# Pair interactions of a recommender tower: one accumulating DMA for two rounds of products, sums four rounds behind, and a weight ring of half the size

## The chip, the cores and the metric

The kernel runs on one core of one Trainium2 chip. The metric is the time of one execution on the device in microseconds (us); the number given for a kernel is the median over its runs. Beside it stands one execution that the hardware profiler recorded; every row of the trace comes from that one.

## The reference, cut to what matters

```
e = stack of 32 embeddings per row of the batch, gathered from 32 tables    # 2048 x 32 x 64
for each of the 496 pairs (i, j), i < j:                                     # field-pair interaction
    z[:, pair] = sum over the 64 columns of (e[:, i] @ w[pair]) * e[:, j]    # w: 496 x 64 x 64
h = concat(z, dense_ctx)                                                     # 2048 x (496 + 16)
h = relu(h @ W_top1 + b_top1)        # 512 -> 512
h = relu(h @ W_top2 + b_top2)        # 512 -> 256
y = h @ W_top3                       # 256 -> 1
```

Everything is float32. The 496 matrices w are some 8 MB and are used once for every tile of the batch.

## The kernel before, in words

**Tiles, units, rounds.** The batch of 2048 is cut into four tiles of 512. Fields are taken two at a time as "duos": the embeddings of two fields, transposed, fill the 128 partitions of one slot of e_t, with the 512 rows of the tile along the free axis. A unit is one step of the interaction: two concurrent matmuls of 64 rows (L334, L335) multiply the two halves of a duo by weights and write two banks of main_ps, and one VectorE instruction (L423) multiplies both banks, 128 x 1024 elements, by the embeddings of the other side into two rows of prod. A tile has 128 units; four of them in a row make a round, so a tile has 32 rounds (ROUND, ROUNDS). Rounds whose four units are all of the kinds "low" and "high" are called full (the list FULL): 2, 4, 5, 7, 8, 9, 11 to 14, 16 to 20, 22 and 24 to 31, 24 of the 32. In these the first and the second two units differ only in which half of the 64 columns they cover, so their products may be added element by element.

**Folds and sums.** The products of a round still have to be summed over the partitions. reduce_round (L338) does that on TensorE with matmuls against columns of ones (L359), eight output rows a unit into z_ps. For a full round the kernel saves half of these: GpSimd issues an accumulating DMA, a "fold" (L241 to L248), which adds the second four rows of prod onto the first four, 128 partitions x 8 KB; then reduce_round needs 8 matmul instructions instead of 16. The last PAST rounds of the last tile stay unfolded (UNFOLDED), as nothing is left to hide the DMA. The sum of round r is put behind the four units of round r + PAST, with PAST = 3; prod has room for P_SLOTS = 16 units, four rounds. VectorE waits before it writes a slot until the sum that read it is done (L412). After each eight rounds ScalarE copies z_ps to a column of z_sb (L464), and SP adds rows of the context by small DMAs (L298).

**Order of the work.** One list, EVENTS, written by order_events, gives the order of TensorE, ScalarE, GpSimd and SP alike: units, sums, z copies, the transposes of the duos of the next tile (one each two rounds, from round 23 of a tile to round 21 of the next) and the seven steps of the dense layers of the tile before, in rounds 4 to 16.

**GpSimd's queue.** GpSimd issues the 512 indirect gathers (L235; eight for a duo, 128 rows of 64 floats each) and the folds. After the last unit of each round of EVENTS it issues up to four gathers, as far as slots of emb are free, then waits for the products of the round (L245 or L264) and, in a full round, issues the fold. All DMAs issued by GpSimd go through one software queue, the page's q0.

**SP's queue.** SP loads the weights (load_weights, L273) in parts of 8 units, 512 KB, into a ring of W_SLOTS = 64 units. A part is asked for when TensorE has used the part whose place it takes (L276). At the start SP asks for one part, waits for the first duo's gathers (L282), then asks for the seven others, the rest of the indices and the weights of the dense layers. SP also sends y out (L301) once ScalarE has written it to y_sb (L479).

**Buffers that the change touches** are w_sb, prod and y_sb (L171 to L173).

Of the kernel before, what the change touches and what calls it, by code (L numbers as in the profile page):

```python
# [8 lines left out]
TILE = 512  # L9
# [58 lines left out]
ROUNDS_KT = ROUNDS // KTILES  # L68
W_SLOTS, W_PART = 64, 8
W_PARTS = W_SLOTS // W_PART  # L70
MAIN = 3
P_SLOTS = 16
PAST = 3
LAG = 4
# [5 lines left out]
FULL = [r for r in range(ROUNDS) if all(PIECES[2 * r + h][0] == "low" for h in range(2))]  # L80
DMA_FOLDS = FULL
DVE_FOLDS = []
POOL_GATHERS = 4
# [67 lines left out]
def dlrm_tower(nc, const, ids, wsrc, w1, w2, w3, b1, b2, ctx_t, tables, out):  # L151
# [4 lines left out]
    with ExitStack() as stack:  # L156
# [15 lines left out]
        prod = sb("prod", [P, 2 * P_SLOTS, TILE])  # L172
        y_sb = sb("y_sb", [1, TILE])  # L173
        z_sb = sb("z_sb", [P, KTILES, TILE])
        h1 = sb("h1", [P, HID1 // P, TILE])
        h2 = sb("h2", [P, HID2 // P, TILE])
        w1_sb = sb("w1_sb", [P, KTILES, HID1])
        w2_sb = sb("w2_sb", [P, HID1 // P, HID2])
# [18 lines left out]
        products = sem("products")  # L197
        folded = sem("folded")
        dma_folded = [sem(f"dma_folded{k}") for k in range(4)]
# [3 lines left out]
        y_out = sem("y_out")  # L203
        block = stack.enter_context(nc.Block())

        def duo_number(t, m):
# [13 lines left out]
        def _(pool):  # L220
# [19 lines left out]

            def fold(t, r):  # L241
                n = len(DMA_FOLDS) * t + DMA_FOLDS.index(r)
                s = 2 * ((NUNIT * t + ROUND * r) % P_SLOTS)

                pool.wait_ge(products, NUNIT * t + ROUND * (r + 1))  # L245
                pool.nop(nofuse=True)
                pool.dma_start(prod[:, s:s + 4, :].rearrange("p a n -> p (a n)"), prod[:, s + 4:s + 8, :].rearrange("p a n -> p (a n)"),  # L247
                               accum_op=ALU.add).then_inc(dma_folded[n % 4], 16)  # L248

            todo = [(n, k) for n in range(TILES * DUOS) for k in range(2 * SUBS)]  # L250
            seen = 0
            for kind, t, n in EVENTS:
                if kind == "duo":
                    seen = duo_number(t, n) + 1
                elif kind == "unit" and n % ROUND == ROUND - 1:
                    paced = t > 0 or n > 10 * ROUND
                    room = len([g for g in todo if g[0] < seen + ahead(g[0])])
                    for _ in range(min(room, POOL_GATHERS) if paced else room):
                        gather(*todo.pop(0))
                    if n // ROUND in DMA_FOLDS and (t, n // ROUND) not in UNFOLDED:  # L260
                        fold(t, n // ROUND)
                    elif paced:

                        pool.wait_ge(products, NUNIT * t + n + 1)  # L264
                        pool.nop(nofuse=True)
# [4 lines left out]
        def _(sp):  # L270
# [8 lines left out]

            load_weights(0)  # L280

            sp.wait_ge(gathered[0], GATHERS)  # L282
            for n in range(1, W_PARTS):
                load_weights(n)
# [5 lines left out]
            for kind, t, n in EVENTS:  # L290
# [8 lines left out]
                elif kind == "mlp" and n == MLP_STEPS - 1:  # L299
                    sp.wait_ge(evicted, EVICTED["mlp", t, n])  # L300
                    sp.dma_start(out[:, t * TILE:(t + 1) * TILE], y_sb[:, :]).then_inc(y_out, 16)  # L301
            sp.wait_ge(y_out, 16 * TILES)

        @block.tensor
        def _(pe):
# [32 lines left out]
            def reduce_round(t, r):  # L338
# [3 lines left out]
                pe.wait_ge(products, NUNIT * t + ROUND * (r + 1))  # L342
                whole = (t, r) in UNFOLDED or r not in DVE_FOLDS + DMA_FOLDS
                if not whole and r in DVE_FOLDS:
                    pe.wait_ge(folded, len(DVE_FOLDS) * t + DVE_FOLDS.index(r) + 1)
                if not whole and r in DMA_FOLDS:
                    n = len(DMA_FOLDS) * t + DMA_FOLDS.index(r)
                    pe.wait_ge(dma_folded[n % 4], 16 * (n // 4 + 1))
# [56 lines left out]
        def _(dve):  # L405
            for t in range(TILES):
                for u, (kind, m, q) in enumerate(UNITS):
# [9 lines left out]
                    else:  # L417
# [6 lines left out]
                      .then_inc(products, 1)  # L424
                    if u % ROUND == 1 and n >= ROUND and (u // ROUND - 1) % ROUNDS in DVE_FOLDS:

                        dve.wait_ge(products, n - 1)
                        s = 2 * ((n - ROUND - 1) % P_SLOTS)
                        low, high = prod[:, s:s + ROUND, :], prod[:, s + ROUND:s + 2 * ROUND, :]
                        nc.vector.tensor_tensor(low, low, high, ALU.add).then_inc(folded, 1)  # L430
            if ROUNDS - 1 in DVE_FOLDS:
                dve.wait_ge(products, NUNIT * TILES)
                s = 2 * ((NUNIT * TILES - ROUND) % P_SLOTS)
                low, high = prod[:, s:s + ROUND, :], prod[:, s + ROUND:s + 2 * ROUND, :]
                nc.vector.tensor_tensor(low, low, high, ALU.add).then_inc(folded, 1)

        @block.scalar
        def _(act):
# [27 lines left out]
            def mlp(t, n):  # L466
                if t == 0 and n == 0:
                    act.wait_ge(mlp_in, 5 * 16)
                act.wait_ge(mlp_ps, MLP_STEPS * t + n + 1)
                bank = mlp_bank(t, n)  # L470
                if n < HID1 // P:
                    ins = nc.scalar.activation(h1[:, n, :], bank[:, :], ACT.Relu, bias=b1_sb[:, n:n + 1])  # L472
# [3 lines left out]
                else:  # L476
                    if t > 0:
                        act.wait_ge(y_out, 16 * t)
                    ins = nc.scalar.activation(y_sb[:, :], bank[0:1, :], ACT.Copy)  # L479
                ins.then_inc(evicted, 1)  # L480
# [64 lines left out]
```

## Time and profile before

| | |
|---|---|
| median of 3 runs | 940.63 us (938.32 to 944.5) |
| the profiled execution | 948.82 us |
| its span, first to last instruction | 947.0 us |
| busy: TensorE, VectorE, GpSimd, ScalarE | 795.0, 595.3, 587.3, 195.8 us |
| accumulating DMAs (folds) | 93, 1 MB each |
| gathers issued by GpSimd | 512 |
| bytes moved by DMA | 150.65 MB, 159 GB/s over the span |

The busy times are unions over an engine's instructions; matmuls are pipelined, so a busy TensorE is not a TensorE at its peak. The time between the profiled execution and its span, 1.82 us, lies outside the kernel's instructions. In the page "PE" is TensorE, "DVE" VectorE, "ACT" ScalarE, "POOL" GpSimd, "SP" SyncE; "PEld" is TensorE's loading of weights into its array; L359 is line 359 of the kernel before.

### The profile page before, as it was taken

Reading aid. Unit: us, or ns where it says so; the run is one execution under the profiler, and the core shown is the slowest. Engines: PE = TensorE matmul, PEld = TensorE weight load, DVE = VectorE, ACT = ScalarE, POOL = GpSimd, SP = SyncE. Lnnn points to the kernel's source line nnn. Section 1 sums busy time; section 2 is a strip of 40 time slices with the busy share of each in tenths; the row PEclk is TensorE's granted clock in tenths of the full one; section 3 lists DMA queues with packets and bytes.
Section 4 is the critical chain, followed back from the end, with each engine's and each line's share of the span. In section 5 each row is a group of like instructions: output and inputs, shape, how many; then the busy total and the mean of one; then the engine's idle time right before and its main releaser. Section 6 shows DMA issues by size and latency. Waiting matters only on the chain.

```text
span 947.0 us, 10279 instructions
## 1 busy us (share of the span) xinstructions
PE 795.0 (84%) x3816; PEld 286.3 (30%) x3816; DVE 595.3 (63%) x512; ACT 195.8 (21%) x333; POOL 587.3 (62%) x609
## 2 busy tenths in 40 slices
PE   0444858987798899999698799999798799999999
PEld 0111322332232333333232233333232233333333
DVE  0043547876595566688496466678497366679970
ACT  1221212121221222211131212311122123120001
POOL 6756676677677567677677466677677466761100
PEclk9967979999899999999799799999799799999999
DMA  4414449988797668889797487889799368878850
GB/s 152 156 41 91 87 90 220 215 182 196 149 223 180 122 156 190 178 193 202 155 225 181 90 178 162 183 189 205 157 210 224 85 150 173 177 162 167 162 106 1
DMA packets 40329, 150.65 MB, mean 159 GB/s; under 512 B 11284, under 2 KB 11668, under 8 KB 28248
## 3 DMA queue, kind: packets, MB, share of 16 engines
q0 software_dynamic: 29776, 114.33, 61.1%
q1 hardware_dynamic: 10504, 35.67, 10.7%
q8 instruction: 31, 0.51, 0.2%
q14 instruction: 18, 0.15, 0.0%
HBM read 52.43 MB, written 0.01 MB: 55 GB/s over the span
## 4 chain that ended last, share of the span: by engine, by line
PE 53%; POOL 19%; issue 11%; DMA 9%; another core or an unknown queue 4%; DVE 4%; ACT 0%; POOLq 0%; DVEq 0%
PE main_ps L334 29%; POOL emb L235 17%; PE z_ps L359 12%; DMA prod<-prod 9%; PE x_ps L390 8%; DVE prod L423 4%; PE main_ps L390 2%; PE x_ps L314 2%; POOL prod L247 2%; PE main_ps L335 1%; DMA idx<-in_ids 0%; ACT y_sb L479 0%; POOLq L232 0%; DVEq L412 0%
## 5 line engine op out<-in xcount | busy, mean ns | idle before, releaser
L423 DVE TENSOR_TENSOR prod<-main_ps,quad_t 128x1024 f32<-128x1024 f32 x448 | 524.0, 1218 | 211.0 <-PE main_ps L335 126.0
L235 POOL DMA_INDIRECT emb<-in_tbl,idx x512 | 495.6, 968 | 202.3 <-issue 147.7
L334 PE MATMUL main_ps<-e_t,w_sb 64*128 64x512 f32 x1024 | 500.4, 625 | 89.4 <-ACT e_t L446 34.9
L335 PE MATMUL main_ps<-e_t,w_sb 64*128 64x512 f32 x1024 | 500.4, 625 | 0.0
L334 PEld LDWEIGHTS main_ps<-e_t,w_sb 64*128 64x128 f32 x1024 | 184.6, 193 | 356.9 <-issue 225.0
L359 PE MATMUL z_ps<-prod,const_sb 128*32 128x512 f32 x1304 | 175.6, 633 | 25.8 <-DMA prod<-prod 22.0
L335 PEld LDWEIGHTS main_ps<-e_t,w_sb 64*128 64x128 f32 x1024 | 184.6, 193 | 0.0
L247 POOL DMA_DIRECT2D prod<-prod x93 | 91.5, 989 | 115.9 <-DVE prod L423 108.4
L423 DVE TENSOR_TENSOR prod<-main_ps,e_t 128x1024 f32<-128x1024 f32 x64 | 78.1, 1220 | 111.9 <-PE main_ps L335 83.2
L457 ACT ACTIVATE quad_t<-x_ps 32x512 f32<-32x512 f32 x224 | 131.2, 586 | 2.6
L446 ACT ACTIVATE e_t<-x_ps 128x512 f32<-128x512 f32 x64 | 38.2, 597 | 439.0 <-PE x_ps L314 226.9
L359 PEld LDWEIGHTS z_ps<-prod,const_sb 128*32 128x32 f32 x1304 | 31.1, 111 | 152.1 <-issue 82.5
L314 PE MATMUL x_ps<-const_sb,emb 128*128 128x128 f32 x256 | 44.6, 300 | 34.7 <-DMA emb<-in_tbl,idx 34.6
L314 PEld LDWEIGHTS x_ps<-const_sb,emb 128*128 128x128 f32 x256 | 28.6, 148 | 88.6 <-issue 65.6
L390 PE MATMUL x_ps<-z_sb,w_sb 128*128 128x512 f32 x96 | 44.7, 608 | 0.0
L464 ACT ACTIVATE z_sb<-z_ps 128x512 f32<-128x512 f32 x16 | 9.6, 597 | 168.6 <-PE z_ps L359 124.2
L390 PE MATMUL x_ps<-h,w_sb 128*128 128x512 f32 (+1 forms) x64 | 29.7, 602 | 0.0
L390 PEld LDWEIGHTS x_ps<-z_sb,w_sb 128*128 128x128 f32 x96 | 17.5, 192 | 28.9 <-issue 28.9
L472 ACT ACTIVATE h<-x_ps,b_sb 128x512 f32<-128x512 f32 x12 | 8.2, 687 | 76.4 <-PE x_ps L390 69.8
L390 PEld LDWEIGHTS x_ps<-h,w_sb 128*128 128x128 f32 (+1 forms) x64 | 9.8, 163 | 19.2 <-issue 18.4
L390 PE MATMUL main_ps<-z_sb,w_sb 128*128 128x512 f32 x32 | 14.0, 595 | 0.0
L475 ACT ACTIVATE h<-x_ps,b_sb 128x512 f32<-128x512 f32 x6 | 4.1, 687 | 34.5 <-PE x_ps L390 34.5
(11 smaller groups left out, 24.2 us busy)
## 6 DMA issues: line engine op xcount, KB each, us to landing
prod<-prod POOLq DMA_DIRECT2D x93, 1024.0 KB
w_sb<-in_w SPq DMA_DIRECT2D x65, 512.0 KB
emb<-in_tbl,idx POOLq DMA_INDIRECT x512
w_sb<-in_w SPq DMA_DIRECT2D x1, 1024.0 KB
z_sb<-in_ctx SPq DMA_DIRECT2D x64, 2.0 KB
idx<-in_ids SPq DMA_DIRECT2D x1, 192.0 KB
const_sb<-in_const SPq DMA_DIRECT2D x1, 125.0 KB, 2.1
idx<-in_ids SPq DMA_DIRECT2D x1, 64.0 KB, 2.0
```

Of the source, the lines that this page charges most:

```text
L235: pool.indirect_dma_start(out=emb[:, n % G_SLOTS, s, odd * EMBED:(odd + 1) * EMBED], out_offset=None, in_=tables[f], in_offset=bass.Indire ...
L247: pool.dma_start(prod[:, s:s + 4, :].rearrange("p a n -> p (a n)"), prod[:, s + 4:s + 8, :].rearrange("p a n -> p (a n)"), accum_op=ALU.ad ...
L314: last = nc.tensor.transpose(x_ps[:, s * P:(s + 1) * P], emb[:, n % G_SLOTS, s, :], ident)
L334: nc.tensor.matmul(main_ps[:, slot, :], w_sb[LOW, u % W_SLOTS, :], even[LOW, 0, :], start=True, stop=True)
L335: nc.tensor.matmul(main_ps[:, slot + 1, :], w_sb[UP, u % W_SLOTS, :], odd[UP, 0, :], start=True, stop=True)\
L359: last = nc.tensor.matmul(z_ps[32 * g:32 * g + 32, :], lhs, prod[:, slot + x, :], start=(rr == 0 and p < 2), stop=(rr == ROUNDS_KT - 1 and ...
L390: last = nc.tensor.matmul(dst, lhs, x[:, k, :], start=(k == 0), stop=(k == depth - 1))
L423: nc.vector.tensor_tensor(prod[:, s:s + 2, :], main_ps[:, slot:slot + 2, :], e_q, ALU.mult)\
L446: last = nc.scalar.activation(e_duo(t, m)[:, 0, :], x_ps[:, :], ACT.Copy)
L457: last = nc.scalar.activation(quad_t[to:to + BLOCK, quad_slot(t, q), h, :], x_ps[rows:rows + HALF, :], ACT.Copy)
L464: nc.scalar.activation(z_sb[:, kt, :], z_ps[:, :], ACT.Copy).then_inc(z_out, 1)
L472: ins = nc.scalar.activation(h1[:, n, :], bank[:, :], ACT.Relu, bias=b1_sb[:, n:n + 1])
```

## The change

A fold now covers two full rounds r and r + 1 where r is even and both are full: (4,5), (8,9), (12,13), (16,17), (18,19), (24,25), (26,27), (28,29), (30,31). The single full rounds 2, 7, 11, 14, 20 and 22 keep a fold of their own. The DMA of a pair is issued after the products of its second round and moves 128 partitions x 2 x 8 KB. Sums come four rounds behind instead of three (PAST = 4), so the last four rounds of the last tile stay unfolded. prod holds 24 units instead of 16, the ring of weights 32 instead of 64. All four parts that fit the ring are asked for at the start, without the wait for the first gathers. y is written to the first row of h1 instead of a buffer of its own; ScalarE's wait for the y of the tile before moves from the last step of the dense layers to the first. Code for folds on VectorE, which the kernel before didn't use (DVE_FOLDS was empty), is dropped.

```
-W_SLOTS, W_PART = 64, 8
+W_SLOTS, W_PART = 32, 8
...
-P_SLOTS = 16
-PAST = 3
+P_SLOTS = 24
+PAST = 4
...
-DMA_FOLDS = FULL
-DVE_FOLDS = []
+DMA_FOLDS = [(r, r + 1) if r % 2 == 0 and r + 1 in FULL else (r,) for r in FULL if r % 2 == 0 or r - 1 not in FULL]
+FOLD_OF = {r: f for f in DMA_FOLDS for r in f}
...
-        y_sb = sb("y_sb", [1, TILE])
...
+        y_sb = h1[0:1, 0, :]
...
+        halves = prod[:, :, :].rearrange("p (r h a) n -> p r h (a n)", h=2, a=ROUND)
...
-            def fold(t, r):
-                n = len(DMA_FOLDS) * t + DMA_FOLDS.index(r)
-                s = 2 * ((NUNIT * t + ROUND * r) % P_SLOTS)
+            def fold(t, rounds):
+                n = len(DMA_FOLDS) * t + DMA_FOLDS.index(rounds)
+                s = (NUNIT * t + ROUND * rounds[0]) % P_SLOTS // ROUND
+                low, high = (halves[:, s:s + len(rounds), h, :] for h in range(2))
-                pool.wait_ge(products, NUNIT * t + ROUND * (r + 1))
+                pool.wait_ge(products, NUNIT * t + ROUND * (rounds[-1] + 1))
                 pool.nop(nofuse=True)
-                pool.dma_start(prod[:, s:s + 4, :].rearrange("p a n -> p (a n)"), prod[:, s + 4:s + 8, :].rearrange("p a n -> p (a n)"),
-                               accum_op=ALU.add).then_inc(dma_folded[n % 4], 16)
+                pool.dma_start(low, high, accum_op=ALU.add).then_inc(dma_folded[n % 4], 16)
...
-                    if n // ROUND in DMA_FOLDS and (t, n // ROUND) not in UNFOLDED:
-                        fold(t, n // ROUND)
+                    if (t, n // ROUND) not in UNFOLDED and any(n // ROUND == f[-1] for f in DMA_FOLDS):
+                        fold(t, FOLD_OF[n // ROUND])
...
-            load_weights(0)
-            sp.wait_ge(gathered[0], GATHERS)
-            for n in range(1, W_PARTS):
+            for n in range(W_PARTS):
                 load_weights(n)
...
-                whole = (t, r) in UNFOLDED or r not in DVE_FOLDS + DMA_FOLDS
+                whole = (t, r) in UNFOLDED or r not in FOLD_OF
...
+                if n == 0 and t > 0:
+                    act.wait_ge(y_out, 16 * t)
...
-                    if t > 0:
-                        act.wait_ge(y_out, 16 * t)
-                    ins = nc.scalar.activation(y_sb[:, :], bank[0:1, :], ACT.Copy)
+                    ins = nc.scalar.activation(y_sb, bank[0:1, :], ACT.Copy)
```

## Rows read from the trace of the kernel before

**Rows 1.** The page: engines' busy time, share, instructions; chain of waits by engine.

```profile
PE 795.0 (84%) x3816; PEld 286.3 (30%) x3816; DVE 595.3 (63%) x512; ACT 195.8 (21%) x333; POOL 587.3 (62%) x609
...
PE 53%; POOL 19%; issue 11%; DMA 9%; another core or an unknown queue 4%; DVE 4%; ACT 0%; POOLq 0%; DVEq 0%
```

**Rows 2.** Busy time by stretch: stretch, length, engines (instructions), clock, DMA share, GB/s.

```profile
466.00:516.00 50.00, 45.67 (x244) 16.79 (x240) 40.90 (x36) 12.11 (x21) 38.83 (x40) 0.99 0.98 220
...
525.00:628.00 103.00, 99.82 (x458) 36.33 (x460) 66.24 (x58) 26.61 (x46) 63.15 (x66) 0.97 0.70 153
```

**Rows 3.** Who waited for whom: us in total, times, longest.

```profile
PE z_ps L359 <- DMA prod<-prod: 22.0, 18, 2.4
...
DVE prod L423 <- remote: 90.1, 26, 13.8
...
SPq L278 <- PE main_ps L335: 514.5, 41, 21.2
```

**Rows 4.** Timeline of VectorE, round 3 of tile 2: start, us, instruction, [idle before].

```profile
525.34 1.22 DVE L423 TENSOR_TENSOR prod<-main_ps,e_t 128x1024 f32<-128x1024 f32 x1 [8.10 <-remote]
```

**Rows 5.** Timeline of GpSimd, long run of tile 1: fold, gather, three gathers more, fold.

```profile
485.54 1.00 POOL L247 DMA_DIRECT2D prod<-prod  x1
486.85 1.06 POOL L235 DMA_INDIRECT emb<-in_tbl,idx  x1 [0.30 <-issue]
...
491.68 1.01 POOL L247 DMA_DIRECT2D prod<-prod  x1
```

**Rows 6.** DMA queues in 466 to 516 us: packets, MB, share of 16 engines.

```profile
q0 software_dynamic: 1989, 8.35, 83.5%
q1 hardware_dynamic: 717, 2.59, 13.8%
```

**Rows 7.** DMA view of 874 to 884 us: busy tenths in 40 slices; queue.

```profile
DMA  0000000000090940909909096090960000002000
...
q0 software_dynamic: 145, 1.05, 51.9%
```

**Rows 8.** Timeline of GpSimd: fold of tile 1's round 25, fold of tile 3's round 22.

```profile
466.94 0.98 POOL L247 DMA_DIRECT2D prod<-prod  x1 [5.54 <-DVE prod L423]
...
875.35 0.84 POOL L247 DMA_DIRECT2D prod<-prod  x1 [9.01 <-DVE prod L423]
```

**Rows 9.** The tile emb: gathers, ns min/median/max, first and last start in us.

```profile
L235 POOL DMA_INDIRECT emb<-in_tbl,idx x512: 938/947/1182, 3.7 to 847.8; - x171
```

**Rows 10.** Timeline of TensorE, sums of the short runs of tiles 0 and 1.

```profile
216.48 1.06 PE L359 MATMUL z_ps<-prod,const_sb 128*32 128x512 f32 x8 [2.39 <-DMA prod<-prod]
...
443.58 1.06 PE L359 MATMUL z_ps<-prod,const_sb 128*32 128x512 f32 x8 [0.89 <-DMA prod<-prod]
```

**Rows 11.** Timeline of TensorE, tile 1: the sums of rounds 28 to 31.

```profile
497.86 1.06 PE L359 MATMUL z_ps<-prod,const_sb 128*32 128x512 f32 x8 [1.50 <-DMA prod<-prod]
503.27 1.07 PE L359 MATMUL z_ps<-prod,const_sb 128*32 128x512 f32 x8 [0.71 <-DMA prod<-prod]
509.29 1.06 PE L359 MATMUL z_ps<-prod,const_sb 128*32 128x512 f32 x8 [0.73 <-DMA prod<-prod]
515.38 1.07 PE L359 MATMUL z_ps<-prod,const_sb 128*32 128x512 f32 x8 [1.39 <-DMA prod<-prod]
```

**Rows 12.** Timeline of TensorE, tile 3: the sums of rounds 25 and 27.

```profile
902.14 1.07 PE L359 MATMUL z_ps<-prod,const_sb 128*32 128x512 f32 x8
...
911.40 1.07 PE L359 MATMUL z_ps<-prod,const_sb 128*32 128x512 f32 x8
```

**Rows 13.** Timeline of VectorE, tile 3: products of rounds 25 and 26, then 27 to 31.

```profile
884.94 9.25 DVE L423 TENSOR_TENSOR prod<-main_ps,quad_t 128x1024 f32<-128x1024 f32 x8 [0.87 <-PE main_ps L335]
895.05 23.14 DVE L423 TENSOR_TENSOR prod<-main_ps,quad_t 128x1024 f32<-128x1024 f32 x20 [0.87 <-PE main_ps L335]
```

**Rows 14.** The chain that ended last, in order of time: a folded sum; the last sums.

```profile
887.46 0.99 PE z_ps L359 x8
...
916.10 6.15 PE z_ps L359 x56
```

**Rows 15.** Timeline of SP at the start: the eight first loads of weights.

```profile
1.68 17.03 SPq L278 DMA_DIRECT2D w_sb<-in_w  x8
```

More of the change, by code:

```diff
@@ L197, in dlrm_tower @@
         products = sem("products")
-        folded = sem("folded")
         dma_folded = [sem(f"dma_folded{k}") for k in range(4)]
@@ L300, in _ @@
                     sp.wait_ge(evicted, EVICTED["mlp", t, n])
-                    sp.dma_start(out[:, t * TILE:(t + 1) * TILE], y_sb[:, :]).then_inc(y_out, 16)
+                    sp.dma_start(out[:, t * TILE:(t + 1) * TILE], y_sb).then_inc(y_out, 16)
             sp.wait_ge(y_out, 16 * TILES)
@@ L342, in reduce_round @@
                 pe.wait_ge(products, NUNIT * t + ROUND * (r + 1))
-                whole = (t, r) in UNFOLDED or r not in DVE_FOLDS + DMA_FOLDS
[L344 to L347, printed above, removed]
+                whole = (t, r) in UNFOLDED or r not in FOLD_OF
+                if not whole:
+                    n = len(DMA_FOLDS) * t + DMA_FOLDS.index(FOLD_OF[r])
                     pe.wait_ge(dma_folded[n % 4], 16 * (n // 4 + 1))
@@ L424, in _ @@
                       .then_inc(products, 1)
[L425 to L435, printed above, removed]
         @block.scalar
```

## The prediction, made before the changed kernel was run

> **What bounds the kernel now.** I read the page first. TensorE is busy for 84% of the span, VectorE for 63%, GpSimd for 62%, and the chain of waits is split too: 53% on TensorE, 19% on GpSimd, 9% on DMAs [rows 1]. No engine fills the span, so the bound has to be read by stage. The middle of a tile carries the dense layers of the tile before and is paced by TensorE, busy for 99.82 of 103 us in tile 2 with the DMA engines at 0.70 [rows 2]. The end of a tile is where sums wait: rounds 16 to 20, all of them full (the short run below), and 24 to 31 (the long run).
>
> The waits come next. TensorE's sums (L359) waited 22.0 us for accumulating DMAs, 18 times; VectorE waited 90.1 us for releases that the profile can't name; SP waited 514.5 us for TensorE, so weights are asked for long before they are used, and no row has TensorE waiting for weights [rows 3]. The 22.0 us are the ceiling of what earlier sums can return directly. A good part of the unnamed waits is a few long ones, as the 8.10 us before 525.34 [rows 4]; nothing in the trace ties them to the lines changed, and I leave them where they are.
>
> Who makes the sums late? In the long run GpSimd issues a fold, four gathers, a fold, with no idle time but the 0.30 us between instructions: 485.54 to 491.68, 6.14 us a round [rows 5]. That looks like a GpSimd bound. But over the same stretch the DMA engines are at 0.98 [rows 2], and their queues show why: 83.5% of 50 us for folds and gathers, 13.8% for weights [rows 6]. 0.98 x 6.14 = 6.0 us of DMA work a round. **Two resources have the same pace there**, and only one of them is relieved.
>
> What one fold costs the DMA engines: a lone one, issued at 875.35, begins to move about 1.2 us later (the first slice that is not 0, 0.25 us each), ends at about 882, and took 51.9% of 10 us on all 16 engines = 5.19 us [rows 7, 8]. So issue to landing is about 7.0 us, and a DMA over two rounds needs 5.2 us more: 12.2 us.
>
> **The change, part by part.**
>
> *Fewer issues.* Folds go from 93 to 58 (9 pairs and 6 single rounds a tile, less the two pairs of the unfolded end). 35 issues less, at 1.0 us and the 0.30 us before the next gather [rows 5]: 45 us of GpSimd. The trace has no accumulating DMA over 256 rows of 8 KB; its issue lies between 1.0 us (as the fold with half of them) and 2.0 us (twice that). I take 1.1, since a gather, which reads an index for each of its 128 rows besides, takes 0.95 us at the median, no more than the fold [rows 9]. Where does it count? Not in the middle of a tile, where GpSimd waits for products; not after 848 us, where the gathers have ended [rows 9]; and in the long runs the DMA engines keep the pace at 6.0 against 6.14, some 0.1 us a round. There remains tile 0, where the short run's sums wait for late issues (2.39 us in one case) [rows 10]: five issues fewer ahead of round 24 give 5 x 1.3 = 6.5 us, less the 5.2 us that a pair lands later: **-1.3** (bounds -6.5 and +3).
>
> *Pairs, and a lag of four.* Before, round r's fold goes out after r's products and its sum comes after round r+3's matmuls. Now a pair goes out after r+1's products and the first sum comes after round r+4: three rounds again, for twice the bytes. The first sum of a pair has 5.2 us less to spare, the second about as much as before. In the long run of tile 1 the count is simple: from the fold of round 25, issued at 466.94 [rows 8], the DMA engines had seven folds to move until the sum at 515.38 [rows 11]. Round 24's fold had gone before. Now 24 travels with 25, so eight are to be moved: 466.94 + 1.2 + 8 x 6.0 + 0.2 = 516.3 to 517.3 (the larger if the first byte takes 2 us), with round 30's sum at the place where round 31's stands now. I take +1.9 us for tiles 1 and 2 each: **+3.8**. Bounds: if the engines could do 5.7 a round, the waits of the four sums from 497.86 to 515.38 (1.50, 0.71, 0.73 and 1.39 us) go [rows 11], -4.3 a tile; if gaps come between pairs, +6 a tile (second rival). The short run of tiles 1 and 2 has one wait of 0.89 in tile 1 [rows 10]; pair (18,19) starts behind pair (16,17) there: **+1** together (0 to +4).
>
> *The last tile.* No gathers, and rounds at 4.63 us (two in the 9.26 from 902.14 to 911.40) [rows 12]. Pair (26,27): products ready at 895.05 + 4.62 = 899.67, and the queue is free when pair (24,25) has landed, 889.56 + 0.55 + 12.2 = 902.3 (round 25 is half of the eight products from 884.94) [rows 13]. 902.3 + 10.4 = 912.7 against a sum due at 911.40: 1.3 us late; (24,25) lands at its due time of 902.14 [rows 12]. The short run there has the same shape, and now also some weights, whose last requests come 32 units later. Together **+2.5** (0 to +5).
>
> *The end.* Four rounds instead of three are summed unfolded: eight matmuls more. After the last product 72 stand in place of the 56 that took 6.15 us (16 x 0.11 = +1.8), while one sum of eight, 0.99 us, less stands before it [rows 14]: **+0.8**.
>
> *Weights.* 32 slots instead of 64. A part of 8 units is asked for when the part four before it is used up, 24 units ahead: six rounds of at least 4.63 us, 27.8 us. In the stretch above four issues of weights took 13.8% of 50 us, 1.7 us each [rows 6]; even behind a whole pair of folds (10.4 us) they land in time. SP's queue passes two other waits, for the sums' copies (the context rows) and for y; both come in the order of TensorE's own events, within a round of the request behind them. At the start three loads no longer wait for the first gathers, and five fewer follow them: SP's eight issues stand between 1.68 and 18.71 us now [rows 15]. Some 5 us of weights (three loads) move under the first eight gathers, which GpSimd needs until 3.7 + 8 x 1.25 = 13.7 us to issue [rows 5, 9]. **0** (-3 to +3).
>
> *y in h1's first row, one more wait.* ScalarE's wait for the y of the tile before stands ahead of the first layer; that DMA was issued some 20 rounds earlier, over 90 us. Behind the wait are h1 and the embeddings' copies, so it would cost if it were ever late; the 90 us cover it. The last column of z comes one round later, directly ahead of the first layer, whose first three products (of four) cover ScalarE's one copy; uncovered, it would cost that copy once a tile. **0**.
>
> Sum: -1.3 + 3.8 + 1 + 2.5 + 0.8 = **+6.8 us**. The profiled execution took 948.82 us (span 947.0), 8.2 above the median of the three runs, 940.63; I put the difference on the median: **947 us**.
>
> A rule that speaks against my reading: the row gives 5.19 us of transfer for 1 MB [rows 7], so 10.4 for a pair. The Trainium skill (DMA: Bandwidth & Descriptors, Anatomy of one DMA) has about 2.0 us fixed and 436 KB a us beyond; by it a pair would land after an estimated 6.8 us, and the time would be the first rival's. The trace disagrees for this accumulating copy: its bytes take twice that.
>
> **The rivals.**
>
> *GpSimd is the bound.* For it: its unbroken issues [rows 5], and its 19% of the chain of waits [rows 1]. Against it: the DMA share of 0.98 [rows 2]. If the DMA engines can be pressed further, sums are on time and the 22.0 us of waits go: 940.6 - 22.0 + 0.8 = 919; half of it, 930. A time of 930 or less, chance 0.22.
>
> *Gaps between pairs* (the slower side). Single folds kept the queue full; a pair can be issued only when its second round is done, and its first byte comes 1.2 to 2 us later. If the queue runs dry before each of the three later pairs of a long run, 3 x 2.0 x 3 tiles = 18 us, and with the end and the last tile's 3.3 it is 940.6 + 21 = 962. It decides if the DMA share of the long run falls below about 0.9. For it: TensorE stops for a late sum and products then stop too, so one late pair delays the next issue. Against it: two pairs can be under way at once. Chance 0.28.
>
> *The pair costs GpSimd as much as two* (the change saves nothing there): tile 0's gain goes, its pairs are later by 5, and it ends at 953. Chance 0.08.
>
> **How the numbers follow.** Forecast 0.42. What a measurement can tell from no change is about 1%, 931 to 950. Its own range is 938 to 953, so about a tenth of the whole lies above 950 with it and the third rival. Faster 0.22, the first rival; slower 0.28 and 0.08, and 0.02 of the forecast's upper end; within 1% the remaining 0.40. The range 924 to 964 leaves out the full first rival and the extremes of the second.
>
> **What would show it.** In the long run: fold issues 11 to 12 us apart, the DMA share still at 0.95 or more, sums waiting once for each pair rather than once for each round; waits of L359 for folds of 20 to 35 us in all. Last tile: one or two waits of 1 to 2 us in rounds 28 to 31. GpSimd's busy time down by about 30 us (58 issues). If the share stays high and the long run still gets shorter by 4 us or more, my DMA pace is wrong; if the unnamed waits move or vanish, the sum is off by 6 to 8 us for each, either way.

## The result, and the profile after

The changed kernel takes **971.89 us** (median of 10 runs, 964.3 to 978.65) against 943.64 us for the kernel before in the same comparison (938.32 to 952.97): a ratio of **1.031, 95% interval 1.027 to 1.036**. It is slower by some 28 us. The forecast was 947, with a range of 924 to 964, so the time lies outside the range on the slow side. The profiled execution took 977.25 us, its span is 975.5 us. Executions that took over 1.5% longer than their kernel's fastest belong to a slower state that any kernel shows now and then, and the times and ratios below leave them out (two of four for e2).

The page of the changed kernel (busy times; DMA queues; chain of waits by engine) answers to [rows 1]:

```profile
PE 812.0 (83%) x3824; PEld 290.5 (30%) x3824; DVE 595.4 (61%) x512; ACT 196.2 (20%) x333; POOL 560.0 (57%) x574
...
q0 software_dynamic: 29088, 113.28, 60.9%
...
PE 53%; DMA 21%; issue 10%; POOL 6%; another core or an unknown queue 5%; DVE 4%; ACT 2%; POOLq 0%; DVEq 0%
...
L252 POOL DMA_DIRECT2D prod<-prod x58 | 68.4, 1180 | 114.8 <-DVE prod L422 98.5
```

GpSimd was relieved as the forecast said (587.3 to 560.0 us), and its share of the chain fell from 19% to 6%. The share of DMAs rose from 9% to 21%: what ended last moved from GpSimd's issues (before, 17% gathers and 2% folds) to the landing of folds. The waits, to be read against [rows 3]:

```profile
PE z_ps L358 <- DMA prod<-prod: 44.6, 16, 5.9
...
DVE prod L422 <- remote: 68.2, 26, 12.8
```

The sums' waits for folds doubled, from 22.0 us in 18 pieces of at most 2.4 to 44.6 us in 16 pieces of up to 5.9. The unnamed waits of VectorE fell by 22 us.

In the long runs of tiles 1 and 2 the busy table by stretch (columns as in [rows 2]) shows full DMA engines and a TensorE that stands still for 13% and 18% of the time:

```profile
487.00:527.00 40.00, 34.79 (x168) 11.66 (x168) 28.36 (x25) 9.32 (x16) 27.15 (x27) 0.91 1.01 214
702.00:742.00 40.00, 32.70 (x168) 11.65 (x166) 28.08 (x25) 9.32 (x16) 27.11 (x27) 0.96 1.00 216
```

Cutting the two traces at the end of the last product of each tile on VectorE tells where the time went. The last three columns belong to three experiments below, which differ from the changed kernel in which rounds share a DMA and in having eight semaphores for folds instead of four; every column is the profiled execution of that kernel.

| us | before | changed | single folds (e1) | pairs in tile 0 only (e11) | pairs in tiles 1 to 3 only (e2) |
|---|---|---|---|---|---|
| tile 0, from the start | 284.1 | 311.1 | 275.4 | 307.9 | 274.6 |
| tile 1 | 214.3 | 215.6 | 211.7 | 205.9 | 221.5 |
| tile 2 | 217.8 | 215.0 | 212.4 | 212.0 | 216.5 |
| tile 3 | 201.9 | 202.8 | 198.4 | 197.4 | 207.1 |
| after the last product | 28.8 | 31.1 | 30.6 | 30.6 | 31.1 |
| span | 947.0 | 975.5 | 928.5 | 953.7 | 950.8 |

Of the 28.5 us between the first two columns **27.0 arise in tile 0**. What happens there, in the timelines of GpSimd and TensorE of the changed kernel (start, us, instruction, [idle before]):

```profile
127.42 1.36 POOL L252 DMA_DIRECT2D prod<-prod  x1
...
143.03 1.94 PE L358 MATMUL z_ps<-prod,const_sb 128*32 128x512 f32 x8 [5.92 <-DMA prod<-prod]
...
175.79 1.93 PE L358 MATMUL z_ps<-prod,const_sb 128*32 128x512 f32 x8 [5.49 <-DMA prod<-prod]
201.37 1.93 PE L358 MATMUL z_ps<-prod,const_sb 128*32 128x512 f32 x8 [3.26 <-DMA prod<-prod]
234.98 1.94 PE L358 MATMUL z_ps<-prod,const_sb 128*32 128x512 f32 x8 [2.19 <-DMA prod<-prod]
```

Pair (4,5) goes out at 127.42, 17.0 us after its products, because gathers stand ahead of it in GpSimd's queue; the first sum can start at 143.03, 15.6 us after the issue. The next three rows are the same for pairs (8,9), (12,13) and (16,17): **each of these four pairs stops TensorE once**, by 2.2 to 5.9 us (the fifth, (18,19), by 0.3). The eight matmuls behind a stop take 1.93 us instead of 1.06, and the granted clock is low there. The busy table of the changed kernel by stretch:

```profile
139.00:146.00 7.00, 2.96 (x12) 0.82 (x14) 0.00 (x0) 0.00 (x0) 2.77 (x3) 0.51 1.03 230
146.00:156.00 10.00, 10.00 (x60) 3.49 (x56) 8.59 (x8) 2.83 (x5) 4.87 (x5) 1.00 0.40 101
```

In the stretch with the stop TensorE is busy for 2.96 of 7 us at 0.51 (1.2 GHz); in the next it is busy throughout at 1.00 (2.4 GHz). Over the whole of tile 0 TensorE is busy for 198.0 us at a mean granted clock of 0.85, where the kernel before is busy for 186.2 us at 0.89, with eight matmuls fewer. By an estimate from these, some 11 of the 27 us are the same work at the lower clock; the rest is idle time.

### The profile page after: what moved, and what is told of

Same layout as the page of the kernel before. It is cut to its first block, busy times and chain, and to the rows that moved or that the text cites. A ratio compares the mean times of both kernels' runs of the same rounds, so it can differ in the third digit from the quotient of the medians.

```text
span 975.5 us, 10250 instructions
## 1 busy us (share of the span) xinstructions
PE 812.0 (83%) x3824; PEld 290.5 (30%) x3824; DVE 595.4 (61%) x512; ACT 196.2 (20%) x333; POOL 560.0 (57%) x574
## 4 chain that ended last, share of the span: by engine, by line
PE 53%; DMA 21%; issue 10%; POOL 6%; another core or an unknown queue 5%; DVE 4%; ACT 2%; POOLq 0%; DVEq 0%
PE main_ps L335 28%; DMA prod<-prod 21%; PE z_ps L358 11%; PE x_ps L389 7%; POOL emb L239 5%; DVE prod L422 4%; PE x_ps L315 3%; PE main_ps L389 2%; ACT quad_t L445 1%; PE main_ps L336 1%; ACT e_t L434 0%; POOL prod L252 0%; ACT L434 0%; ACT h L468 0%
## 5 line engine op out<-in xcount | busy, mean ns | idle before, releaser
L335 PE MATMUL main_ps<-e_t,w_sb 64*128 64x512 f32 x1024 | 513.0, 636 | 77.2 <-ACT e_t L434 28.8
L336 PE MATMUL main_ps<-e_t,w_sb 64*128 64x512 f32 x1024 | 513.0, 636 | 0.0
L335 PEld LDWEIGHTS main_ps<-e_t,w_sb 64*128 64x128 f32 x1024 | 187.4, 197 | 357.8 <-issue 233.0
L358 PE MATMUL z_ps<-prod,const_sb 128*32 128x512 f32 x1312 | 177.9, 638 | 47.9 <-DMA prod<-prod 44.6
L336 PEld LDWEIGHTS main_ps<-e_t,w_sb 64*128 64x128 f32 x1024 | 187.4, 197 | 0.0
L252 POOL DMA_DIRECT2D prod<-prod x58 | 68.4, 1180 | 114.8 <-DVE prod L422 98.5
L358 PEld LDWEIGHTS z_ps<-prod,const_sb 128*32 128x32 f32 x1312 | 31.1, 111 | 171.0 <-issue 113.2
L315 PE MATMUL x_ps<-const_sb,emb 128*128 128x128 f32 x256 | 47.0, 312 | 36.2 <-DMA emb<-in_tbl,idx 35.1
```

The lines of the kernel that those rows point to most:

```text
L252: pool.dma_start(low, high, accum_op=ALU.add).then_inc(dma_folded[n % 4], 16)
L315: last = nc.tensor.transpose(x_ps[:, s * P:(s + 1) * P], emb[:, n % G_SLOTS, s, :], ident)
L335: nc.tensor.matmul(main_ps[:, slot, :], w_sb[LOW, u % W_SLOTS, :], even[LOW, 0, :], start=True, stop=True)
L336: nc.tensor.matmul(main_ps[:, slot + 1, :], w_sb[UP, u % W_SLOTS, :], odd[UP, 0, :], start=True, stop=True)\
L358: last = nc.tensor.matmul(z_ps[32 * g:32 * g + 32, :], lhs, prod[:, slot + x, :], start=(rr == 0 and p < 2), stop=(rr == ROUNDS_KT - 1 and ...
```

## The experiments

Ratios are to the kernel before in the same set, that is on the same chip. Three sets (e1 to e4, e9 to e12, e13 and e14) ran on chips where the kernel before takes 942 to 945 us, three (e5 to e8, e15 and e16, e17 and e18) where it takes 925 to 932; the first and the last of these three ran on one chip, at 931.6 and 925.5 us, so some 6 us between two sets are no difference of the kernels. Intervals are 95%. Code is cut to the lines that matter.

**e1: single folds, all else as changed.** (With eight semaphores for folds instead of four, as in e2, e3, e5 to e7, e9 to e12, e14 and e16; that it isn't they that gain, e11 shows below: with eight and pairs, tile 0 is as long as in the changed kernel, within 3.2 us.)

```
-DMA_FOLDS = [(r, r + 1) if r % 2 == 0 and r + 1 in FULL else (r,) for r in FULL ...]
+DMA_FOLDS = [(r,) for r in FULL]
```

> Every full round is folded by a DMA of its own; lag of four rounds, 24 slots of products and the ring of 32 stay. Theory A (the pair is the cause: its data arrive 14 to 16.5 us after issue where a single one takes 7.0 to 7.4 when nothing is ahead of it, and tile 0, where GpSimd is late anyhow, pays about 27 us for it): the 28 us go, and as the sums have a round more to spare than before, the 22.0 us of waits for folds fall below 8: 925 to 945 us. Theory B (lag of four, the slots or the ring of weights cost the time): 962 us or more.

929.66 us, ratio 0.983 (0.979 to 0.986). **Theory A**: without the pairs the change is a gain, and the pairs cost 42 us against that. The busy table of e1 for the long run of tile 1:

```profile
454.00:492.00 38.00, 38.00 (x204) 13.85 (x198) 32.31 (x28) 9.98 (x18) 28.93 (x30) 0.97 0.98 222
```

and its timeline of TensorE with the sums of rounds 26 and 27 there:

```profile
479.71 1.06 PE L358 MATMUL z_ps<-prod,const_sb 128*32 128x512 f32 x8
484.93 1.07 PE L358 MATMUL z_ps<-prod,const_sb 128*32 128x512 f32 x8
```

TensorE is busy for the whole stretch at a DMA share of 0.98, the share at which I had called the DMA engines the pace. No sum here has a wait, and the waits of all sums for folds are under 1 us.

**e10: e1 again**, on another chip.

> The kernel of e1_singles once more, beside e9 and e11 on one chip. A ratio of 0.98 to 0.99 to the kernel before, if the first result holds; 0.995 or more would mean that it belonged to one chip.

931.57 us, ratio 0.990 (0.985 to 0.995). It holds.

**e2 and e11: pairs in a part of the tiles.** e2 has single folds in tile 0 and pairs in the others, e11 the reverse.

```
...
+FOLDS = [(t, f) for t in range(TILES) for f in ([(r,) for r in FULL] if t == 0 else PAIRED)]
...
```

> Single folds in tile 0, pairs in tiles 1 to 3, all else as changed. Theory A, with its claim that nearly all of the loss arises in tile 0: 942 to 950 us, the end of tile 0's products near 284 us as before. If the loss belongs to pairs in every tile, or to something that is not the pair: 958 us or more.

> The mirror of e2: lag of four, pairs in tile 0, single folds in tiles 1 to 3. Theory A with the loop of tile 0: its products end near 305 to 312 us, GpSimd waits 15 us or more for transposes there, and the time is 20 to 30 us above e10. If the late end of tile 0 is made good in the later tiles: within 10 us of e10.

e2 took 949.57 us (two runs, 946.49 and 952.64; 944.59 before), e11 957.08 (ratio 1.016, 1.011 to 1.020). Pairs in tile 0 alone cost 25.5 us against e10, pairs in tiles 1 to 3 alone some 20 against e1 (22.6 in the table's tiles); together they cost 42. So the table's reading "all of the loss is in tile 0" is half of the truth. e2 lies in its 942 to 950 by luck: tile 0 ends at 274.6 us, not near 284, and the later tiles take the difference. Beside the kernel before, tiles 1 to 3 of the changed kernel look unharmed (633.4 against 634.0 us) because there the gain of the longer lag (622.5 in e1) goes back to the pairs. e11 is as expected: tile 0 ends at 307.9 us, and GpSimd waits 20.6 us for transposes there.

**e12: single folds, lag of three.** `PAST = 3`, 24 slots and the ring of 32.

> Single folds, 24 slots, ring of 32, but sums three rounds behind as before. If the lag of four is what gained: a ratio of 0.995 to 1.005 to the kernel before, and the waits of sums for folds near 22 us again. If the slots gained: like e10.

943.02 us, ratio 1.000 (0.997 to 1.003), the waits for folds 13.1 us (11 times; near 22 expected). Beside e10 on the same chip, **the lag of four is the gain**, 11.5 us; slots, ring and semaphores show no gain.

**e3: two single DMAs at the pair's moment**, each with its own semaphore.

```
...
+LAST = {r: r + 1 if r % 2 == 0 and r + 1 in FULL else r for r in FULL}
...
-                pool.wait_ge(products, NUNIT * t + ROUND * (rounds[-1] + 1))
+                pool.wait_ge(products, NUNIT * t + ROUND * (LAST[rounds[0]] + 1))
...
```

> At the moment of the pair two single DMAs are issued, each with a semaphore of its own; GpSimd pays 1.3 us more for each pair. If the size of one DMA that lands as a whole is what hurts (A1), the first round's sum is released about 6 us earlier: 950 to 960 us. If waiting for the second round's products is what hurts, that is the later issue (A2), or GpSimd's time, nothing comes back: 968 to 985 us.

935.38 us, ratio 0.991 (0.987 to 0.995): better than either theory said. In the timelines of GpSimd and TensorE in e3 both DMAs of (4,5) go out at the moment of the pair, and the first sum starts 9.2 us later:

```profile
127.35 1.93 POOL L253 DMA_DIRECT2D prod<-prod  x2
...
136.51 1.06 PE L360 MATMUL z_ps<-prod,const_sb 128*32 128x512 f32 x8
```

It has not waited at all; in the changed kernel it stopped until 143.03. The sums' waits for folds are 5.6 us in the whole execution. Waiting for the second round's products (A2) costs little, 5.7 us against e1; 36 of the 42 us come back with two completions in place of one.

**e7: the two DMAs of e3, but the first sum waits for both** (the edit to e3).

```
-                    n = len(DMA_FOLDS) * t + DMA_FOLDS.index(FOLD_OF[r])
-                    pe.wait_ge(dma_folded[n % 8], 16 * (n // 8 + 1))
+                    for f in sorted({r, LAST[r]}):
+                        n = len(DMA_FOLDS) * t + DMA_FOLDS.index((f,))
+                        pe.wait_ge(dma_folded[n % 8], 16 * (n // 8 + 1))
```

> As e3_two_at_pair_time (two single DMAs at the pair's moment), but the first round's sum waits for both to land, as it must with a pair. If the common landing is what costs (A1): 955 to 972 us, most of the way back to the changed kernel. If the slower packets of the two-round DMA cost (0.75 us against 0.66 for 8 KB, 1.4 us a pair): 936 to 948 us.

960.55 us, ratio 1.027 (1.020 to 1.035). **The common landing (A1)** is the larger part: with it most of the loss is back, though nothing is moved or issued otherwise than in e3. The changed kernel on this chip takes 967.73 (e17, in another set): some 7 us are left for the two-round DMA itself, which moves its bytes more slowly (below). By ratio, 0.991 in e3, 1.027 here and 1.047 in e17, the common landing is two thirds; e3 itself was not run on this chip. The split differs by tile: tile 0's products end at 286.9 us in e3, 296.7 in e7 and 306.8 in e17, so that in tile 0 the two-round DMA itself costs as much as the common landing.

**e5 and e6: a lag of five**, for pairs and for single folds; the dense layers start two rounds later, as their input does; the last four rounds stay unfolded.

```
-PAST = 4
+PAST = 5
-MLP_ROUNDS = (4, 6, 8, 10, 12, 14, 16)
+MLP_ROUNDS = (6, 8, 10, 12, 14, 16, 18)
...
```

> Pairs stay, sums come five rounds behind (still 24 slots, the dense layers two rounds later). The pair's landing of 13.8 to 16.5 us stood against three rounds of 4.6 to 5.2 us, 13.9 to 15.6; a fourth round gives 18.5 us or more. Theory A (a pair lands later than the slack it has): the waits of sums for folds fall from 44.6 to under 12 us and the time to 930 to 948 us; what remains is tile 0, where the pair goes out late. Rival (bytes: the pair's packets of 8 KB take 0.75 us against 0.66, so a full round costs the DMA engines 6.0 us and the runs of folds stay as long, whatever the lag): 958 us or more.

> Single folds, lag of five. With a lag of four the sums wait for folds hardly at all, so theory A has nothing left to gain: 926 to 936 us, within 1% of e1_singles. If slack still pays (hidden waits): under 922 us.

e5 took 949.99 us (ratio 1.023, 1.014 to 1.033), 17.7 less than the changed kernel on the same chip (e17, in another set). It falls between the two expectations. The mechanism is theory A's: in the waits of e5 the sums stand for a fold once,

```profile
PE z_ps L358 <- DMA prod<-prod: 5.1, 1, 5.1
```

and tiles 1 and 2 take 211.9 and 211.2 us, no longer than with single folds on that chip (215.4 and 211.6). But tile 0 still ends at 296.0 us (271.7 in e6). e6 took 924.38 (ratio 0.994, 0.990 to 0.998): within 1% of e1, as expected, if a little under the 926 to 936 named.

**e9: lag of five, pairs from tile 1 on.** e5 with e2's list.

> Lag of five; single folds in tile 0, pairs in tiles 1 to 3. In e5_pairs_lag5 tile 0's products end at 296.0 us against 275.4 with single folds, while tiles 1 to 3 take as long as with single folds (211.9, 211.2 and 195.4 against 211.7, 212.4 and 198.5). Theory C (with a lag of five all that a pair costs arises in tile 0, where GpSimd waits 22 us for TensorE's transposes before it may gather on): 15 to 22 us less than e5, at a ratio of 0.98 to 1.00 to the kernel before, and GpSimd's wait for transposes in tile 0 back at about 5 us. If the time of tile 0 is only shifted and paid again later: a ratio of 1.01 or more.

931.20 us, ratio 0.987 (0.983 to 0.991), level with e10: with one more round of slack and no pairs in tile 0 a two-round DMA does no harm, and no good either. Theory C's place is confirmed: what is left of the loss at a lag of five is tile 0.

**e4 and e8: weights.** e4 gives the changed kernel the old start (three loads behind the first gathers), e8 the kernel before the ring of 32, asked for at once.

```
...
 e4:             load_weights(0)
+                sp.wait_ge(gathered[0], GATHERS)
 e8: -W_SLOTS, W_PART = 64, 8
     +W_SLOTS, W_PART = 32, 8
...
```

> The start as before: the loads of weights after the first wait for the first eight gathers. The traces differ by 2.3 us at the end of round 2 and by 5.3 us the other way at round 3. If the start takes part in the loss: 3 to 8 us less than the changed kernel, 964 to 969 us; if not, within 3 us of it.

> The kernel before with the ring of 32 weights asked for at once, nothing else. My forecast for this part was 0 (-3 to +3): 941 to 948 us against the 944.6 of the kernel before in these runs. If the ring is the source of the 14.6 us that single folds with a lag of four gained: 930 to 936 us. If it costs: over 950 us.

e4: 973.29 us, ratio 1.031 (1.028 to 1.035), the changed kernel's. e8: 930.48, ratio 0.998 (0.994 to 1.002; the microseconds expected were those of e1's chip). Neither part moves the time.

**Is GpSimd's wait in tile 0 a link or a symptom?** Idle time of GpSimd from 100 to 312 us, changed kernel, then e1 (gathers, then folds; busy us, mean ns | idle before, what ended it):

```profile
L239 POOL DMA_INDIRECT emb<-in_tbl,idx x117 | 112.3, 960 | 61.4 <-issue 34.4 <-PE x_ps L315 22.3 <-remote 2.4
L252 POOL DMA_DIRECT2D prod<-prod x13 | 15.8, 1213 | 19.7 <-DVE prod L422 18.5 <-issue 1.1
```

```profile
L239 POOL DMA_INDIRECT emb<-in_tbl,idx x137 | 132.6, 968 | 51.8 <-issue 38.4 <-DVE prod L422 6.0 <-PE x_ps L315 4.6
L252 POOL DMA_DIRECT2D prod<-prod x24 | 24.1, 1020 | 3.5 <-DVE prod L422 3.4
```

With pairs GpSimd, which is late in this tile, stands 22.3 us for transposes (x_ps) that lie behind the stopped sums in TensorE's order, and 18.5 for products; it issues 20 gathers fewer in the same time. Theory C made this the link that makes pairs dear: a late pair stops TensorE, the transposes come late, GpSimd waits, the next pair goes out late.

**e13 and e14** let GpSimd gather six duos ahead in tile 0, with pairs and with single folds.

```
-    return 2 if n < 10 else 3 if n < DUOS else G_SLOTS
+    return 2 if n < 10 else G_SLOTS
```

> The changed kernel, but from the eleventh duo on GpSimd may gather six duos ahead of the transposes instead of three, so that in tile 0 it does not wait for TensorE. Theory C (in tile 0 late pairs cost most through the loop: TensorE stands for the pair, its transposes come late, GpSimd waits 22 us for them and issues the next pair late): GpSimd's wait for transposes in tile 0 falls under 6 us, tile 0's products end at or below 300 us instead of 311, and the time falls by 10 to 20 us. Rival (the wait is a symptom; only the pair's landing itself costs): GpSimd's wait goes, the time stays within 6 us of the changed kernel.

> The same edit on single folds with a lag of four, where GpSimd waits only 4.6 us for transposes in tile 0. Theory C: within 5 us of single folds without the edit (a ratio of 0.98 to 0.99 to the kernel before). If it gains as much here as on the pairs, the loop is not what makes pairs dear; if it loses, gathers ahead of folds delay the folds.

1004.18 us (ratio 1.068, 1.060 to 1.075) and 972.03 (1.032, 1.024 to 1.039). Neither theory's time came, and the edit did not ask the question (e14 met its last case, gathers that delay folds): the same function also decides how many gathers stand ahead of a fold in GpSimd's queue. Pair (4,5) went out 47.0 us after its products instead of 17.0, and e13's wait for transposes was still 22.9 us. What it does show: in tile 0 the place of a fold behind the gathers is worth 32 us with pairs and, against e10, 40 without.

**e15 and e16** keep the order and loosen the wait alone, to the last reader of the buffer.

```
-                if n >= ahead(n) and k == 0:
+                past = ahead(n) if n < 10 else G_SLOTS
+                if n >= past and k == 0:
-                    pool.wait_ge(transposed, n - ahead(n) + 1)
+                    pool.wait_ge(transposed, n - past + 1)
```

> e13 moved gathers ahead of the folds as well and so asked another question. Here the order of GpSimd's queue stays as changed to the instruction; only its wait is loosened: from the eleventh duo on a gather waits for the transposes six duos back (its buffer's last reader), not for those three back. Theory C (the loop: late pair, TensorE stands, transposes late, GpSimd waits 22 us for them, next pair late): that wait falls under 6 us and the time falls by 10 to 20 us from the changed kernel, to a ratio of 1.01 to 1.02. Rival (GpSimd's wait is a symptom, as it waits for the products of the round behind the gathers anyway): the wait moves to products, the time stays within 6 us, a ratio of 1.025 or more.

> The same loosened wait on single folds with a lag of four, whose GpSimd waits only 4.6 us for transposes in tile 0: within 5 us of single folds without it, a ratio of 0.98 to 0.99 to the kernel before, under both theories; 8 us or more either way would mean that the earlier gathers do something of their own.

e15: 957.71 us (ratio 1.036, 1.029 to 1.042); e16: 930.41 (1.006, 1.002 to 1.009). The kernel before took only 925.22 here, so the ratios can't be read against that of the changed kernel on another chip; the next two are on one.

**e17 and e18: the changed kernel, and e15 again, on one chip.**

> The changed kernel itself, beside e18 on one chip, because the kernel before took 943 to 945 us on some chips and 927 to 932 on others, and e15 fell on one of the latter. 964 to 979 us if the changed kernel does not depend on the chip as the kernel before does; GpSimd's wait for transposes in tile 0 again about 22 us, tile 0's products ending near 311 us.

> e15 once more, on the chip of e17. Theory C (the loop through the transposes): 10 to 20 us less than e17, tile 0's products ending 15 to 22 us earlier than e17's. Rival (GpSimd's wait is a symptom, and the 957.7 us of e15 belonged to its chip): within 6 us of e17.

967.73 and 958.38 us: 9.4 us apart, with ratios of 1.047 (1.042 to 1.053) and 1.036 (1.030 to 1.042). GpSimd's idle time in e17, then in e18, as above:

```profile
L239 POOL DMA_INDIRECT emb<-in_tbl,idx x116 | 111.6, 962 | 59.7 <-issue 34.0 <-PE x_ps L315 22.1 <-remote 2.4
L252 POOL DMA_DIRECT2D prod<-prod x14 | 17.0, 1217 | 24.8 <-DVE prod L422 24.5 <-issue 0.2
```

```profile
L239 POOL DMA_INDIRECT emb<-in_tbl,idx x122 | 117.5, 963 | 43.2 <-issue 35.6 <-DVE prod L422 5.2 <-PE x_ps L315 2.5
L252 POOL DMA_DIRECT2D prod<-prod x14 | 17.1, 1218 | 34.8 <-DVE prod L422 20.9 <-issue 13.9
```

The wait for transposes went from 22.1 (e17) to 2.5 us, yet 15 us of it came back as waits for products ahead of gathers (5.2, from none) and as idle time ahead of folds (34.8, from 24.8, 13.9 of it with no wait that the profile shows); tile 0's products end at 300.9 us against 306.8, not 15 to 22 us earlier. **Theory C is a link worth about 9 us**, just under the 10 it asked for; the larger part of tile 0's loss is the stops themselves and the lower clock beside them. How much of that clock's 11 us belongs to the stops, and how much to folds that go out later, no run here separates.

## Why the prediction was wrong, step by step

**The landing of a pair, 12.2 us: mis-sized.** It was 7.0 for a lone fold and 5.2 for the second megabyte. The chain of waits of the changed kernel holds two pairs with their whole way from issue to landing, and the last sums:

```profile
876.67 15.79 DMA prod<-prod
892.60 1.08 PE z_ps L358 x8
...
920.98 15.32 DMA prod<-prod
936.44 1.06 PE z_ps L358 x8
942.84 7.86 PE z_ps L358 x72
```

15.8 and 15.3 us; over all pairs 13.8 to 18.7. Part of the difference is the transfer: pair (4,5) of tile 1, issued at 354.00 with no other fold in flight, in the DMA view of 353.5 to 367.2 us (packets, MB, share of 16 engines):

```profile
q0 software_dynamic: 285, 2.11, 88.1%
```

88.1% of 13.7 us is 12.1 us for 2.1 MB, where [rows 7] gave 5.19 for half of it, and its first packet starts 1.9 us after the issue, where I had read 1.2 (the first slice of [rows 7] that is not 0 starts 1.4 us after 875.35): together 14.0, which is this pair's landing. What the others take beyond that is, as far as the trace shows it, gathers, weights and other folds moved beside them. Three rounds at 4.63 us are 13.9: a pair's landing has no slack left against its first sum in the fastest case, while a single fold, 8.6 us at the median before, has five. I had 1.7 us of slack and called it "three rounds again". The rule of the Trainium skill that I weighed (DMA: Bandwidth & Descriptors, Anatomy of one DMA) would land a pair after an estimated 6.8 us; the trace disagrees by more than the forecast did. Another page of the Trainium skill (Collectives: The Full Stack, The bandwidth ceiling: the fold count and why AG ≠ RS ≠ AR) says of a reduce-scatter that it runs at half the rate of an all-gather because the add needs two source reads; 5.19 us for 1.05 MB, 202 KB a us against the 436 of the first rule, agrees with such a half, though no run here shows the reads.

**"Fewer issues", -1.3 in tile 0: the step that failed.** It weighed 6.5 us of issue time saved against the later landing of one pair. In tile 0 the first five pairs go out 0.6 to 17.0 us after their products and land 15.5 to 16.3 us later, so the later landing is on the path at every one: five stops of 17.1 us in all between 136 and 260 us, some 11 us of work at the lower clock, and within both the 9 us of the loop. Measured: +27.0. The parts that it was built from held within their bounds: a pair's issue costs 1.32 us (taken as 1.1, bounds 1.0 and 2.0), and GpSimd's busy time fell by 27 us (30 expected).

**"Pairs, and a lag of four", +4.8: -1.5, near it by luck.** The marks were there: fold issues 13.0, 11.5 and 15.2 us apart in tile 1 (11 to 12 expected), DMA share 1.01. But rounds 26 to 31 took 39.7 and 39.8 us in tiles 1 and 2 instead of 32.1 and 32.7, +14.8 where +3.8 stood, and rounds 16 to 23 took 4.8 and 6.5 us more where +1 stood for both. The unnamed waits, which I left unchanged, shrank meanwhile, by 22 us in the whole execution: round 25 took 6.5 and 6.1 us instead of 13.7 and 12.3. Tiles 1 and 2 together came to -1.5; against single folds at the same lag (e1) they are 6.5 longer. Nothing in the traces names these waits; that they shrink where TensorE has stopped before is seen, why is not.

**What was left out: the lag's own gain.** I counted the fourth round only as what a pair needs. e12 and e10 give it 11.5 us on one chip, with the sums' waits for folds down from 13.1 us to 0.5. That is the 930 us of the first rival ("sums are on time"), by the lag and not by fewer issues. And e1 refutes the view under both, that the long run is held at 6.0 us a round: GpSimd issued every 6.14 us and fell 5.5 us behind by round 31, while sums came every 4.6 to 5.2; in a run of eight rounds the backlog ends before the slack does.

**"The last tile", +2.5: too small inside, hidden outside.** Its four pairs stop TensorE by 0.59, 2.58, 0.94 and 2.35 us (one or two waits of 1 to 2 us expected) and rounds 16 to 31 took 8.7 us more; earlier rounds gave most of it back, and the tile is 0.9 longer. **"The end", +0.8:** 2.3; the 72 matmuls took 7.86 us against 6.15 for 56 [rows 14], 1.7 of the 1.8 expected for them. **"Weights" and "y in h1's first row", 0:** e4 and e8 bear the weights out (of the eight first loads four go, not five, which changes nothing in the sum); y was not tried alone, and e1, which has it, loses nothing.

**The rivals.** "Gaps between pairs" was nearest with 962, but its mark, a DMA share under 0.9 in the long run, did not show: the DMA engines were full, the sums late all the same, and even its 962 was 10 us short. "GpSimd is the bound" and "a pair costs GpSimd as much as two" (1.32 against 2 x 1.0 us) fall.

## What to carry to other kernels

Two transfers made one share a completion: price the later release of the first consumer at each such transfer, first in the stage where the issue is already late, and not only the bytes and the issues saved. Compare the landing from the trace, queue included, with the slack in rounds; a longer lag gained 11.5 us for single transfers, and merging them lost 42. A full DMA share or an engine that issues without pause bounds a short run only once the slack behind it is used up.

## What the runs showed of the hardware that was not expected

An accumulating DMA over 256 rows of 8 KB costs GpSimd 1.32 us to issue against 1.0 for 128 rows, but moves its 2.1 MB in 12.1 us, where a lone single fold takes 5.19 for half. Two single folds issued back to back in its place are quicker, if not by so much: in tile 3 of e3 those of rounds 4 and 5 land 7.1 and 12.8 us after the first issue (91.3% of 12.85 us on the queue, 11.7, with 0.22 MB of gathers in it), in the changed kernel the pair after 13.9 (90.4% of 13.97, 12.6, with 0.15 MB). The kernel before took 942 to 945 us on some chips and 925 to 932 on others, single folds with a lag of four 930 to 932 on both (e1 and e10; e16 with its loosened wait): their gain of 1 to 2% belongs to the slower chips, and no version was shown to beat both kernels on every chip. Why the kernel before differs so by chip, no run here shows.
